# Attention scores from plain fp32 q and k on row tiles, in place of stacked fp32r operands

**Profiler page.** How to read it: one execution, slowest core, us unless ns; L and a number is a source line. 1 busy time by engine, 2 the same in 40 slices (tenths; PEclk the granted TensorE clock), 3 DMA queues, 4 the chain that set the end, 5 groups by cost and what they waited for, 6 DMA issues and landing times. The chain is left out here.

```text
span 1165.3 us, 20140 instructions
## 1 busy us (share of the span) xinstructions
PE 1079.5 (93%) x6720; PEld 761.6 (65%) x6720; DVE 677.6 (58%) x1424; ACT 498.2 (43%) x877; POOL 465.6 (40%) x366
## 2 busy tenths in 40 slices
PE   4999999999999999999899899989887899999998
PEld 3765667666666765676567667656645777777775
DVE  5425744755575465557546455755444677777775
ACT  3223443433343353324334432432340766666666
POOL 4033543555354345645434564453343222222211
PEclk9889999999999999999999999999958999999999
DMA  6423444334443533343354334333551122222111
GB/s 216 96 87 67 101 93 124 92 92 105 114 102 83 137 101 92 91 128 92 75 122 133 92 91 128 91 69 69 137 146 37 37 73 73 72 72 66 56 57 38
DMA packets 64918, 109.16 MB, mean 94 GB/s; under 512 B 12098, under 2 KB 12610, under 8 KB 64708
## 3 DMA queue, kind: packets, MB, share of 16 engines
q1 hardware_dynamic: 64836, 108.06, 35.0%
HBM read 40.39 MB, written 16.78 MB: 49 GB/s over the span
## 5 line engine op out<-in xcount | busy, mean ns | idle before, releaser
L644 DVE TENSOR_REDUCE negmax<-ps 128x1 f32<-128x128 f32 (+2 forms) x448 | 225.7, 534 | 213.4 <-PE ps L873 209.5
L442 POOL TENSOR_SCALAR_AFFINE_SELECT probs<-probs 128x512 f32<-128x512 f32 x128 | 79.7, 634 | 391.3 <-ACT probs L560 391.3
L560 ACT ACTIVATE probs<-ps 128x512 f32<-128x512 f32 x320 | 181.9, 600 | 89.3 <-PE ps L897 83.3
L869 PE MATMUL ps<-qs 96*128 96x256 f32 (+2 forms) x512 | 171.0, 385 | 6.5 <-DMA qs<-qk 4.4
L897 PE MATMUL ps<-qs 128*128 128x256 f32 (+2 forms) x512 | 149.2, 358 | 10.7 <-ACT probs L560 6.2
L828 PE MATMUL ps<-xnT,wqT 128*128 128x512 f32 x384 | 128.9, 408 | 4.2 <-DVE wqT L615 3.8
L869 PEld LDWEIGHTS ps<-qs 96*128 96x128 f32 x512 | 102.1, 199 | 46.3 <-DVE negmax L644 22.1
L828 PE MATMUL ps<-cxT,wkT 128*128 128x512 f32 x384 | 129.6, 430 | 0.0
L897 PEld LDWEIGHTS ps<-qs 128*128 128x128 f32 x512 | 89.4, 194 | 55.8 <-ACT probs L560 38.4
L1234 DVE TENSOR_TENSOR hT<-gelu,hT 128x512 fp32r<-128x512 f32 x128 | 103.6, 829 | 35.0 <-ACT hT L1218 34.3
L873 PE MATMUL ps<-mask,ident 128*128 128x128 bf16 x512 | 120.6, 236 | 0.0
(11 more groups left out here) (114 smaller groups left out, 1543.9 us busy)
## 6 DMA issues: line engine op xcount, KB each, us to landing
qs<-qk SPq DMA_DIRECT2D x384, 128.0 KB, 2.4
xbuf<-in_x_dram SPq DMA_DIRECT2D x16, 1024.0 KB, 5.3
vc<-in_ctx_dram SPq DMA_DIRECT2D x8, 1024.0 KB, 5.5
x_scratch<-xbuf SPq DMA_DIRECT2D x32, 256.0 KB, 2.5
vc<-x_scratch SPq DMA_DIRECT2D x32, 256.0 KB, 2.6
out_dram<-result SPq DMA_DIRECT2D x32, 256.0 KB, 2.2
probs<-in_L_xattn_Wk_dram SPq DMA_DIRECT2D x1, 1024.0 KB, 7.7
probs<-in_L_xattn_Wq_dram SPq DMA_DIRECT2D x1, 1024.0 KB, 7.2
```

Of the source, the lines that this page charges most:

```text
L560: nc.scalar.activation(probs[:, u, :], score_ps[u % 2][:, :], ACT.Exp, scale=SCALE).then_inc(exp_done, 1)
L644: return nc.vector.tensor_reduce(out, in_, AXIS_X, ALU.max, negate=True)
L869: nc.tensor.matmul(ps[:, c0:c1], qs[0:M_ROW, slot, 0, h, qt * P:(qt + 1) * P], qs[0:M_ROW, slot, 1, h, 0:c1 - c0], start=True, stop=False)
```

**Old kernel.**

| | before |
|---|---|
| median of 3 runs | 1168.39 us (1166.47 to 1168.97) |
| profiled execution | 1167.03 us, span 1165.3 us |
| mean granted TensorE clock | 0.97 |
| TensorE matmul busy | 1079.5 us, 93% |
| VectorE busy | 677.6 us, 58% |
| ScalarE busy | 498.2 us, 43% |
| GpSimd busy | 465.6 us, 40% |

**Reference program.**

```python
qh = split_heads(layernorm(x) @ Wq.T + bq); kh = split_heads(ctx @ Wk.T + bk); vh = split_heads(ctx @ Wv.T + bv)
scores = einsum('bhqd,bhkd->bhqk', qh, kh) / sqrt(32)
scores = where(causal, scores, -inf)
out = einsum('bhqk,bhkd->bhqd', softmax(scores), vh)
x = x + merge_heads(out) @ Wo.T + bo
P = layernorm(x) @ U1; H = gelu(P @ V1 + b1); x = x + (H @ U2) @ V2 + b2
```

**Change tried.**

- q and k stay fp32, with bias, one copy each (`q4`, `k4`: four groups of 512 columns). The stacks, their transfers and the low parts on VectorE are gone.
- A group is six cycles. In a cycle, two heads get scores and the two other heads get the scores for the maxima of the next group, each head on its own 32 rows of TensorE and in its own PSUM bank. Score banks and maxima banks are no longer doubled.
- The maxima are subtracted by fp32r matmuls of two rows (-1 times high and low part), added onto the scores in PSUM.
- The causal mask of the maxima moves to VectorE: one instruction adds the mask and takes the max. The bf16 mask matmuls are gone.
- One exp empties both score banks of a cycle (2 x 512 or 2 x 384).
- Products are spread evenly over the six cycles, 12 matmuls of them kept for the end of the group. The division by the row sums moves into the next group; its sums are made in a buffer of their own.
- The residual has its own buffer (`xres`).

```diff
-        qk = sb("qk", [P, 4, S], F32R)
-        qs = sb("qs", [P, 2, 2, HG, S], F32R)
+        q4 = sb("q4", [P, NG, S])
+        k4 = sb("k4", [P, NG, S])
+        mrow = sb("mrow", [P, 2, S], F32R)
+        minus_ones = sb("minus_ones", [P, P], F32R)
+        max_split = sb("max_split", [P, NT, HG, HD])
+        causal_add = sb("causal_add", [P, S])
+        W_B, W_C2, W_C = 3 * P, 2 * P, 3 * P
+        dsum = sb("dsum", [P, HG, W_B])
+        xres = sb("xres", [P, NT, D])
...
-        score_ps, max_ps, gen_ps, out_ps, den_ps = psum[0:2], psum[2:4], psum[4:6], psum[6], psum[7]
+        score_ps = ctx.enter_context(nc.psum_tensor("score_ps", [P, 2, S], FP32))
+        max_ps = ctx.enter_context(nc.psum_tensor("max_ps", [P, 2, S], FP32))
...
+        CYCLES = 6
+        def made_in(kind, g):
+            if g == 0:
+                return [("q", 2), ("k", 2), ("q", 3), ("k", 3)]
+            if g == 1:
...
+                return [(name, t) for t in range(NT) for name in "oc"]
+            if kind == "last":
+                return []
+            if g == 2:
+                return [("v", 0), ("x", 0), ("v", 1), ("x", 1), ("x", 2), ("k", 0), ("x", 3), ("q", 0)]
+            return [("q", 1), ("k", 1), ("v", 2), ("v", 3)]
+        TAIL = 24
+        def share(kind, g, c):
+            total = sum(w * n for w, n in map(cost, made_in(kind, g)))
+            return total if c == CYCLES else max(0, total - TAIL) * (c + 1) // CYCLES
...
+                        nc.scalar.activation(to[:, pair, :], score_ps[:, :, 0:width], ACT.Exp, scale=SCALE).then_inc(exp_done, 1)
...
-                    return nc.vector.tensor_reduce(out, in_, AXIS_X, ALU.max, negate=True)
+                def take(qt, i, c0, c1):
+                    h = 2 * (1 - c % 2) + i
+                    return nc.vector.tensor_tensor_reduce(out=max_ps[:, i, c0:c1], in0=max_ps[:, i, c0:c1],
+                                                          in1=causal_add[:, S - (c1 - c0):S], scale=1.0, scalar=MASKED,
+                                                          op0=ALU.add, op1=ALU.max, accum_out=rowmax[:, qt, h:h + 1])
...
+            def score_pieces(c):
+                return (((0, 0, 0, S),), ((1, P, 0, W_B),), ((2, 2 * P, 0, W_C2), (3, 3 * P, W_C2, W_C)))[c // 2]
+            def max_pieces(c):
+                return (((3, 0, S),), ((2, 0, W_B),), ((1, 0, W_C2), (0, W_C2, W_C)))[c // 2]
+            def scores(c, g):
+                for n, (kt, q0, c0, c1) in enumerate(score_pieces(c)):
                     for i in range(2):
+                        rows = slice((2 * (c % 2) + i) * HD, (2 * (c % 2) + i + 1) * HD)
+                        nc.tensor.matmul(score_ps[:, i, c0:c1], k4[rows, g, kt * P:(kt + 1) * P], q4[rows, g, q0:q0 + c1 - c0],
+                                         start=(n == 0), stop=False)
+            def less_max(c, g):
+                pieces = score_pieces(c)
+                for n, (kt, q0, c0, c1) in enumerate(pieces):
+                    for i in range(2):
+                        row = (2 * (c % 2) + i) * HD
+                        done = nc.tensor.matmul(score_ps[:, i, c0:c1], minus_ones[row:row + 2, :], mrow[row:row + 2, g % 2, q0:q0 + c1 - c0],
+                                                start=False, stop=(n == len(pieces) - 1))
+                return done
+            def max_scores(c, g):
+                for qt, c0, c1 in max_pieces(c):
+                    for i in range(2):
+                        h = 2 * (1 - c % 2) + i
+                        done = nc.tensor.matmul(max_ps[:, i, c0:c1], q4[h * HD:(h + 1) * HD, g, qt * P:(qt + 1) * P],
+                                                k4[h * HD:(h + 1) * HD, g, 0:c1 - c0], start=True, stop=True)
+                return done
...
+                    for c in range(CYCLES):
+                        if c == 0 and begun:
+                            pe.wait_ge(folded, (grp - 1) * 3 + 1)
...
+                        if begun or c:
+                            pe.wait_ge(exp_done, cycles + c)
+                        scores(c, g)
                         if looks_ahead(kind, g):
+                            pe.wait_ge(max_done, cycles + CYCLES + c)
+                            max_scores(c, (g + 1) % NG).then_inc(max_ready, 1)
...
+                        less_max(c, g).then_inc(score_ready, 1)
+                        go(c)
+                        if c == 0 and begun:
+                            pe.wait_ge(folded, (grp - 1) * 3 + 3)
+                            for qt in range(1, NT):
+                                done = count(qt, lambda h: dsum[:, h, (qt - 1) * P:qt * P], False, qt == NT - 1)
+                            done.then_inc(av_done, 1)
+                        if c == 4:
+                            pe.wait_ge(masked, grp * 4 + 1)
...
+                            if begun:
                                 pe.wait_ge(attn_scaled, grp)
+                            weigh(g, 0, half, lambda h: pa[:, h, :])
+                            count(0, lambda h: pa[:, h, 0:P], True, False)
+                    go(CYCLES)
+                    pe.wait_ge(masked, grp * 4 + 2)
+                    weigh(g, 1, half, lambda h: pb[:, h, :])
                     if looks_ahead(kind, g):
                         maxima_across(b, kind, g, grp + 1)
+                    pe.wait_ge(masked, grp * 4 + 4)
+                    weigh(g, 3, half, lambda h: pc[:, h, W_C2:W_C])
+                    weigh(g, 2, half, lambda h: pc[:, h, 0:W_C2])
```

More of the change, by code:

```diff
@@ L189, in with_maxima @@
[L189 to L199, removed]
+        AHEAD = (keys("c") + [("k", 0)] + keys("x") + [("q", 0), ("v", 0), ("v", 1), ("k", 1), ("q", 1), ("m", 3),
+                                                        ("v", 2), ("v", 3), ("bo",)])
@@ new lines, in looks_ahead, with late, cost, ends_in @@
+        def looks_ahead(kind, g):
+            return not (kind == "last" and g == NG - 1)
+        def late(kind, g):
+            return g == 1 and kind != "first"
+        def cost(key):
+            return (1, 4) if key[0] in "cx" else (2, NK * len(TERMS))
+        TAIL = 24
+        def share(kind, g, c):
+            total = sum(w * n for w, n in map(cost, made_in(kind, g)))
+            return total if c == CYCLES else max(0, total - TAIL) * (c + 1) // CYCLES
+        def ends_in(kind, g, c):
+            out, at = [], 0
+            for key in made_in(kind, g):
+                w, n = cost(key)
+                at += w * n
+                first = min(d for d in range(CYCLES + 1) if share(kind, g, d) >= at)
+                if first == c:
+                    out.append(key)
+            return out
@@ L203, in in_step @@
             for g in range(NG):
-                uses += with_scores(kind, g) + with_maxima(kind, g)
+                uses += made_in(kind, g)
                 if looks_ahead(kind, g):
                     uses.append(("m", g))
-                uses += at_end(kind, g)
             return uses
[L210 to L224, removed]
         def uses_of(kind):
@@ L270, in has_left, with had_left @@
             return emptied[bank_of(kind, key)], bank_use(b, kind, key) + 1
+        def had_left(b, kind, key):
+            prior = {"first": "ahead", "mid": "first", "last": "mid"}[kind]
+            l = uses_of(prior)
+            later = len([u for u in l[l.index(key) + 1:] if bank_of(prior, u) == bank_of(prior, key)])
+            return emptied[bank_of(prior, key)], before(b, kind, lambda l: len(l) // 2) - later
         assert B % 2 == 0
@@ L312, in load_tokens @@
                 sp.dma_start(to, of[bass.ds(b, 1), :, :].rearrange("a (t p) d -> p (a t) d", p=P)).then_inc(loaded, 16)
[L314 to L325, removed]
             def store_x1(b, at, kind, tiles):
@@ L362, in step @@
[L362 to L387, removed]
-                            sp.dma_start(kept.xa[:, t, :], x1_dram[0:1, t * P:(t + 1) * P, :].rearrange("a p d -> (a p) d")).then_inc(xa_loaded, 16)
-                        sp.dma_start(kept.b2_row[:, :], b2.rearrange("(a n) -> a n", a=1)).then_inc(ff_small_loaded, 16)
-                        sp.dma_start(kept.b1c[:, :], b1.rearrange("(m p) -> p m", p=P), allow_slow_non_contiguous=True).then_inc(ff_small_loaded, 16)
-                    if g == 0 and kind != "first":
-                        store_x1(b - 1, b, kind, (0, 1))
@@ new lines, in step @@
+                store_x1(b - 1, b, kind, range(NT))
+                if kind == "last":
+                    sp.wait_ge(gen_ready, use(b, kind, ("k", 3)) + 1)
+                    for i, (_, w, raw) in enumerate(ff_weights):
+                        sp.dma_start(raw, w).then_inc(ff_loaded[i], 16)
+                wait_apart(sp, ident_made, 1, x1_stored, b * (16 * NT))
+                load_tokens(xres[:, :, :], x, b, xres_loaded)
+                if kind == "last":
+                    for t in range(NT):
```

(211 more changed lines are left out.)

392 lines of the change are left out of this document (105 added, 287 removed).

**After the run.** The edit cost 1.2% of the run time.

The kernel after takes 1181.78 us (median of 4 runs, 1178.21 to 1182.24), the kernel before 1167.43 us beside it: ratio 1.0116, 95% interval 1.0091 to 1.0141. That is 14.3 us slower. The profiled spans are 1165.3 and 1179.7 us, 14.4 us apart, so the two traces hold the whole difference.

The account below looks back on a forecast made before the run. The prediction took TensorE to bound the attention part. It summed the old time, groups, last batch and start as 1168 + 8 + 12 - 3 = 1185 us, range 1110 to 1265 us.

Parts of the forecast that it names:

- 8 us for the groups: All 32 attention groups: a net 0.25 us more in each, 8 us added to the kernel.
- 12 us for the last batch: Last batch: last two groups lack products to cover an exp, score banks no longer doubled; 12 us added.
- 3 us taken off at the start: Start of the kernel: the stacks' transfers go, which takes off 3 us.
- Row tiles four abreast: Added fp32 matmuls: row tiles do as well as column tiles, about 5.3 us a group, subtraction about 1.4 us.
- Changes of tiling at 0.1 us: TensorE changes its tiling about twelve times more in a group, about 0.1 us each, 1.2 us a group.
- Net cost of a group, +0.25 us: Each attention group: 7.9 us added against 6.9 us removed, less 0.75 us of wait, net 0.25 us more.
- the work before: Scores and maxima removed from a group: maxima with masks 4.1 us, scores 2.8 us, together 6.9 us.
- TensorE's wait for the split maxima: Wait of 14.3 us in 19 groups should vanish under products left for the end, 0.75 us back a group.

**Why the prediction was right or wrong.**

The forecast was 1185 us, slower; measured were 1181.78 us, slower by 1.16% (1.0091 to 1.0141). The side and the sum came out, but by luck: all three terms that the sum added to the old time missed (8 us for the groups, 12 us for the last batch, 3 us taken off at the start), the loop's jumps were not in it, and the errors cancelled.

The main cause of the measured outcome is not in the steady work. It is two holes, places where TensorE is left without queued work: the uncovered maxima at the start, and the two jumps of the loop over the middle batches. With products put between the first cycles of maxima the kernel took 1170.83 us; with the batches written out 1172.1 us; with both 1158.3 us, 0.85% faster than the kernel before. Filling either brings about 1% of the time, more than the change gains elsewhere.

- **Row tiles four abreast: right.** fp32 on row tiles was priced from fp32 on column tiles (0.99 us for four heads of 512 columns), 5.3 us a group, plus 1.4 us for the subtraction. The cycles measure 1.29, 1.01 and 1.03 us with the subtraction in, 6.7 us a group; with the subtraction left out, four heads of 512 columns take 1.07 us.
- **Changes of tiling at 0.1 us: about right.** Six matmuls of a product between two cycles take 1.58 us (487.44 to 489.02), while twelve in a row take 2.83 us (504.29 to 507.12), so six would take 1.42 us; the 0.17 us for one change in and one out is 1.0 us a group, against 1.2 us forecast. "TensorEngine Tiling (Array Packing)" of the Trainium skill states under Key Properties that a change of tiling mode drains the engine; the trace agrees with it in that the 0.17 us is lost at the changes; no run here separates a drain from other causes.
- **Net cost of a group, +0.25 us: wrong sign, and the mis-sized term is the work before.** That work, the scores and maxima of a group, was put at 6.9 us from the columns of one unit. In the first group of a batch in the kernel before, 17.94 us of TensorE's time (479.72 to 497.66) hold 36 matmuls of products at 0.236 us and 0.99 us of weighing with P; that leaves 8.45 us for scores and maxima, the changes between a product's matmuls and a unit included. The ten units of scores have 3.7 us of it (up to 486.26), where 2.8 us had been estimated, and the maxima 4.75 us, where 4.1 us had been. The same subtraction gives 7.6 us after. The first group indeed falls from 23.85 to 23.1 us. Over a batch less arrives, 102.05 us against 102.6 us (the even batches), or -0.14 us a group. Of the loss the trace shows a part, 9.8 us in 480 us of new waits for VectorE's residual adds; the rest is not told apart, since tiles also moved between the groups.
- **TensorE's wait for the split maxima, expected to vanish: right.** It was 14.3 us in 480 us, and is none in the middle batches.
- **The loop's jumps: not forecast.** The last work ahead of the jump was a product of 12 matmuls, and is now 0.86 us of short matmuls; 3.42 us of pause and a stretch at half clock follow, and the two batches behind a jump take 108.00 and 108.72 us where the others take 102.05 us. With the product put last again, loop kept, the pause is 0.34 us and the kernel takes 1172.02 us. Written out, the kernel before does not gain (1168.38 us beside 1169.07 us): it had the jump covered, with a pause of 0.24 us. "Runtime: NRT & Kernel Launch" of the Trainium skill says under Instruction fetch mechanics that a taken branch to a target outside the fetched window stalls the engine for a fetch; the trace agrees in that in the middle batches TensorE pauses with nothing to wait for at the jumps alone (7.0 us in two) and not without them, but no run here shows that it is a fetch that fills the pause.
- **The start, -3 us: wrong.** The end of the stacks' transfers was expected to give back 3 us there, but the cycles of maxima there have one pair of banks and nothing between them: 19.0 us for what took 10.5 us, and from the third cycle TensorE runs at half clock. The row of maxima for the first group is copied 6.8 us later, where a start 3 us earlier was forecast, and batch 0 adds 1.9 us.
- **The last batch, +12 us: mis-sized.** From its start to the end of the kernel it measures +1.3 us. The uncovered cycles of its last two groups are there (a cycle of the last group takes 2.9 us, 872.33 to 875.20, and TensorE waits 6.5 us for exps, 1.9 us before). But its first three groups end 10 us sooner, 68.2 us against 78.3 us, and all that follows them takes 11.4 us more. The granted clock over these three groups is 0.95, where it was 0.83; TensorE has no stacks to wait for any more, 5.8 us in the last batch before; and the output products moved into the second group. No run tells these apart.

That TensorE's work bounds the steady batches was shown by leaving the subtraction of the maxima out of the kernel with both holes filled: 1132.79 us against 1158.3 us, 25.5 us, where the subtraction is 1.0 to 1.1 us of TensorE in each of 32 groups; a part of the remainder went into longer waits for VectorE's residual adds (15.3 us against 9.8 us in 480 us).

**What to carry to other kernels.**

When the order of work around a loop's end is changed, look at what TensorE has queued at the jump: put a long product last, or write the passes out. A scheme made for the steady state (one pair of banks, covered by products) has to be given something to cover it at its start too, and here a pause cost twice: in itself and in the clock behind it. Here the restructuring left the busy time of the bounding engine about as it was (1079.5 and 1081.1 us), and even with both holes filled it gained 0.85%, although it moves 50.7 MB less.

**What the runs showed of the hardware.**

- The jump of TensorE's loop took 3.4 us with 0.86 us queued ahead of it and 0.34 us with 3.03 us queued (0.24 us with 3.01 us in the kernel before), as if TensorE's sequencer ran ahead of the array by a whole product of 12 matmuls; that it does is read from these three, not shown by itself.
- With one pause of 3.42 us the granted clock was 0.79 over 374 to 390 us, and 1.00 over the same stretch without it. With pauses of 1.35 to 1.8 us between cycles of 1.1 to 1.65 us it was 0.79 over 40 to 80 us, and 1.00 with products between the cycles.
- fp32 on four row tiles, each writing its own PSUM bank, keeps pace: four heads of 512 columns take 1.07 us where four column tiles took 0.99 us in the kernel before.
- The add and max in one instruction on VectorE comes with a second record that reads the accumulator, 141 ns each, beside 716 ns for 512 columns.
